# A graph layer's closing LayerNorm, its statistics, roots and scalings dealt out anew among ScalarE, GpSimd and VectorE

**Profile.** One profiled execution on the slowest core, in us unless ns is written; L12 is line 12 of the kernel. 1 busy time (PEld: TensorE's weight loads), 2 busy tenths in 40 slices (PEclk: granted clock), 3 DMA queues, 4 the chain that ended last, 5 costly groups with the idle time before them and its releaser, 6 DMA issues.

```text
span 712.9 us, 13034 instructions
## 1 busy us (share of the span) xinstructions
PE 554.8 (78%) x2823; PEld 400.6 (56%) x2823; DVE 513.0 (72%) x1450; ACT 350.6 (49%) x1177; POOL 412.3 (58%) x465
## 2 busy tenths in 40 slices
PE   8989999994477777878887678787777778778560
PEld 6989999992245544545555455454544555545340
DVE  5956232112469888878899877888889898798885
ACT  5544445544035464535655536454554555645432
POOL 0000100004777777777777777777777777777892
PEclk9999999997559999999999999999999999999895
DMA  7168869965757675667666776676766677654113
GB/s 209 33 261 327 314 244 333 350 237 168 190 144 191 189 198 156 191 189 193 186 164 197 194 190 183 163 196 187 199 174 173 190 194 198 186 160 118 25 50 132
DMA packets 76259, 134.97 MB, mean 189 GB/s; under 512 B 43752, under 2 KB 50957, under 8 KB 73010
## 3 DMA queue, kind: packets, MB, share of 16 engines
q1 hardware_dynamic: 56052, 76.94, 33.5%
q0 software_dynamic: 19168, 55.52, 29.7%
q10 hardware_dynamic: 960, 1.67, 0.7%
HBM read 100.97 MB, written 33.11 MB: 188 GB/s over the span
## 4 chain that ended last, share of the span: by engine, by line
POOL 31%; issue 25%; PE 20%; DMA 11%; DVE 8%; POOLq 2%; ACT 1%; DVEq 0%; ACTq 0%; SPq 0%
POOL G L550 31%; PE psH L615 13%; DMA G<-table,idx 8%; PE psE L615 4%; PE psH L772 3%; POOLq L546 2%; DVE prod L1004 1%; DVE M L1346 1%; DVE wsc L1015 1%; DMA Wf<-in_WT 1%; DMA attn_b<-in_attn_dst 1%; DVE st L1390 1%; DVE accW L1365 1%; PE psE L740 0%; DVE ohT L1263 0%
## 5 line engine op out<-in xcount | busy, mean ns | idle before, releaser
L550 POOL DMA_INDIRECT G<-table,idx x392 | 374.2, 954 | 203.4 <-issue 112.1
L772 PE MATMUL psH<-M,onehot 128*128 128x264 f32 x880 | 254.9, 419 | 69.0 <-DVE M L1346 67.2
L772 PEld LDWEIGHTS psH<-M,onehot 128*128 128x128 f32 x880 | 164.2, 201 | 119.8 <-issue 54.6
L887 ACT ACTIVATE apart<-iota_f,negslot 128x128 f32<-128x128 f32 x440 | 151.9, 393 | 6.7 <-DMA table<-hbuf 3.0
L1346 DVE TENSOR_TENSOR M<-G,psH 128x528 f32<-128x528 f32 x220 | 151.5, 696 | 0.8 <-PE psH L763 0.8
L1365 DVE TENSOR_TENSOR accW<-psH,accW 128x264 f32 x220 | 94.6, 430 | 33.0 <-PE psH L772 24.3
L895 ACT ACTIVATE onehot<-apart 128x256 f32<-128x256 f32 x220 | 88.1, 401 | 5.0 <-PE psH L772 5.0
L927 ACT COPY ssx<-G 128x16 f32 x220 | 29.8, 204 | 106.6 <-POOLq L541 90.0
L724 PE MATMUL psX<-ohT,sdw 128*64 128x256 bf16 x660 | 62.2, 295 | 15.4 <-DMA sdw<-sdst_d 11.3
L615 PE MATMUL psH<-WSl,xh 128*128 128x448 f32 x192 | 70.8, 369 | 0.3 <-DVE WSl L992 0.2
L615 PE MATMUL psH<-WSh,xh 128*128 128x448 f32 x192 | 70.7, 368 | 0.1
(11 more groups left out here) (189 smaller groups left out, 594.2 us busy)
## 6 DMA issues: line engine op xcount, KB each, us to landing
table<-hbuf SPq DMA_DIRECT2D x22, 1088.0 KB, 5.6
drow<-dst_d SPq DMA_DIRECT2D x22, 640.0 KB, 5.9
sdw<-sdst_d SPq DMA_DIRECT2D x220, 48.0 KB
typ<-typ_d SPq DMA_DIRECT2D x44, 160.0 KB, 5.8
G<-table,idx POOLq DMA_INDIRECT x392
msk<-mask_d SPq DMA_DIRECT2D x22, 160.0 KB
xres<-in_x SPq DMA_DIRECT2D x6, 512.0 KB
xf<-in_xT SPq DMA_DIRECT2D x4, 640.0 KB, 7.1
```

The source lines that it names most:

```text
L550: nc.gpsimd.indirect_dma_start(G[:, g % RING, t, :], None, table, bass.IndirectOffsetOnAxis(ap=idx[:, g, t:t + 1], axis=0)).then_inc(gath[ ...
L772: mm = nc.tensor.matmul(psP[s % 2][:, 0:ROW], onehot[:, s % HOTS, t, :], M[:, s % MSGS, t, :], start=t == 0, stop=t == T - 1)
L887: a_ = nc.scalar.activation(apart[:, s % 2, t, :], iota_f[:, :], ACT.Abs, bias=negslot[:, s, t:t + 1])
```

**Starting point.**

| what | us |
| --- | --- |
| kernel before, median of 3 | 716.09 |
| the profiled execution | 714.49 |
| its span, first to last instruction | 712.9 |
| gathers end (last issue on GpSimd) | 661.85 |
| GpSimd begins with the first piece | 664.80 |
| difference ready (`dif`) | 674.36 |
| last of the ten merges ends | 695.00 |
| VectorE's root by shifts and Newton steps | 701.00 to 703.65 |
| last store issued on the sync queue | 707.05 to 708.10 |

**Reference program.**

```python
h_all = einsum('nf,rof->rno', x, W)                    # 8 relations
scores = leaky(h_src . attn_src + h_dst . attn_dst)    # slope 0.2, per edge and head
amax = maximum(segment_max(scores, dst), 0)
w = exp(scores - amax[dst])
w = w / (segment_sum(w, dst) + 1e-12)[dst]
y = segment_sum(h_src * w, dst)                        # 3125 x 256
x = layernorm(x + y, eps=1e-05)
```

**Patch.** ScalarE takes sums and sums of squares of blocks 0 to 9 (two passes of `activation` with an accumulated output, each pass waiting for the one before), three blocks ahead of the last batch's `weights`, three ahead of the last one-hot, four behind it; VectorE keeps the statistics of the other fifteen, eight in the steps and seven behind them. GpSimd makes the roots of 6, 7 and 5 blocks instead of three times 5, handles the first two blocks of its first piece before it reports the last three groups as arrived, and scales blocks 13 to 17. The last piece's root on VectorE starts from ScalarE's square root and has one Newton step instead of three from a shifted integer. In the last batch the rise of the maximum (`rise`, `ohB`, `riseD`) is computed behind the difference, not ahead of it. ScalarE scales 0 to 12 and 18 to 21 (stored in two halves), VectorE 22 to 24 instead of 21 to 24.

```diff
@@ -59,12 +59,12 @@
 OP, OT, OE, OG = 125, 4, 500, 100
 
 PARTS = [(0, 5), (5, 5), (10, 5), (15, 3), (18, 3), (21, 2), (23, 2)]
-FINAL = 15
-OUTS = [(0, 5), (5, 5), (10, 5)]
-BY_ACT, BY_POOL, BY_DVE = (15, 4), (19, 2), (21, 4)
-CHAIN, LATE = 6, 8
-MAGIC = 0x5F3759DF
-NEWTON = 3
+FINAL = 18
+OUTS = [(0, 6), (6, 7), (13, 5)]
+BY_ACT, BY_DVE = (18, 4), (22, 3)
+ACT_STATS = 10
+ACT_PARTS = [(0, 3), (3, 6), (6, 10)]
+CHAIN, LATE, SOON = 6, 8, 2
 assert LANES * 2 == GROUPS and NB * B == STEPS and FULL == LANES - 1 and OP * OT == OE and OE * OG == E
 
 
...
@@ -250,6 +252,7 @@
         psAB = psC[0:H, 0:2 * B].rearrange("p (s k) -> p s k", k=2)
         psLR = psC[0:BH, 32:32 + 2 * B].rearrange("p (k s) -> p k s", k=2)
         psAl = psC[:, 64:64 + H]
+        alpha_of = lambda b: alpha[:, :] if b < NB - 1 else psC[:, 80:80 + H]
         pair = lambda q: psD[q % 2][:, 0:GE]
 
 
...
@@ -453,15 +455,15 @@
             def store_out(w0, n):
                 sp.dma_start(out[w0 * P:(w0 + n) * P, :].rearrange("(w p) f -> p w f", p=P), xres[:, w0:w0 + n, :]).then_inc(o_st, 16)
 
-            for w0, n in OUTS:
+            for w0, n in OUTS[0:2]:
                 sp.wait_ge(o_act, w0 + n)
                 store_out(w0, n)
+            sp.wait_ge(o_pool, OUTS[2][1])
+            store_out(*OUTS[2])
             sp.wait_ge(o_dve, BY_DVE[1])
             store_out(BY_DVE[0], BY_DVE[1] - 1)
             for lo, hi in ((0, TAIL_SPRAY), (TAIL_SPRAY, TAIL)):
                 sp.dma_start(out[(WINDOWS - 1) * P + lo:(WINDOWS - 1) * P + hi, :], xres[lo:hi, WINDOWS - 1, :]).then_inc(o_st, 16)
-            sp.wait_ge(o_pool, BY_POOL[1])
-            store_out(*BY_POOL)
             sp.wait_ge(o_st, 16 * (len(OUTS) + 5))
 
 
@@ -521,6 +523,8 @@
             pool.nop(nofuse=True).then_inc(edges_ok, 1)
 
 
+            nc.gpsimd.memset(neghalf[:, :], -0.5).then_inc(consts, 1)
+            nc.gpsimd.memset(epsc[:, :], LN_EPS).then_inc(consts, 1)
             pool.wait_ge(rec_out, 16)
             pool.wait_ge(gcol_made, 1)
             pool.nop(nofuse=True)
@@ -551,13 +555,11 @@
                                                  bass.IndirectOffsetOnAxis(ap=idx[:, g, t:t + 1], axis=0)).then_inc(gath[g % FLIGHT], 16)
                 if g >= BEHIND:
                     arrived(g - BEHIND)
-            for g in range(GROUPS - BEHIND, GROUPS):
-                arrived(g)
-
-
-            def normalise(c):
+
+            def normalise(c, lo=0, hi=WINDOWS):
 
                 w0, n = PARTS[c]
+                w0, n = w0 + lo, min(n, hi) - lo
                 pool.wait_ge(rd_made, c + 1)
                 for w in range(w0, w0 + n):
                     a = accW[:, w, :, 0:D]
@@ -571,27 +573,32 @@
 
                 w0, n = OUTS[c]
                 ws = slice(w0, w0 + n)
-                pool.wait_ge(mv_made, w0 + n)
-                nc.gpsimd.tensor_scalar(vare[:, ws], mv[:, ws, 1], 1.0, LN_EPS, ALU.mult, ALU.add).then_inc(var_made, 1)
-                nc.gpsimd.tensor_scalar(nmean[:, ws], mv[:, ws, 0], -1.0, 0.0, ALU.mult, ALU.add).then_inc(var_made, 1)
-                pool.wait_ge(var_made, 2 * c + 2)
-                nc.gpsimd.tensor_tensor(rstd[:, ws], vare[:, ws], neghalf[:, ws], ALU.pow).then_inc(pow_made, 1)
-                pool.wait_ge(pow_made, c + 1)
+                if w0 < ACT_STATS:
+                    pool.wait_ge(part_made, 2 * min(w0 + n, ACT_STATS) + c + 2)
+                if w0 + n > ACT_STATS:
+                    pool.wait_ge(mv_made, w0 + n - ACT_STATS)
+                nc.gpsimd.tensor_scalar(vare[:, ws], mv[:, ws, 1], 1.0, LN_EPS, ALU.mult, ALU.add).then_inc(pow_steps, 1)
+                nc.gpsimd.tensor_scalar(nmean[:, ws], mv[:, ws, 0], -1.0, 0.0, ALU.mult, ALU.add).then_inc(pow_steps, 1)
+                pool.wait_ge(pow_steps, 3 * c + 2)
+                nc.gpsimd.tensor_tensor(rstd[:, ws], vare[:, ws], neghalf[:, ws], ALU.pow).then_inc(pow_steps, 1)
+                pool.wait_ge(pow_steps, 3 * c + 3)
                 nc.gpsimd.tensor_tensor(shift[:, ws], nmean[:, ws], rstd[:, ws], ALU.mult).then_inc(dev_made, 1)
 
-            nc.gpsimd.memset(neghalf[:, :], -0.5).then_inc(neghalf_set, 1)
-            pool.wait_ge(neghalf_set, 1)
-            normalise(0)
+            normalise(0, 0, SOON)
+            for g in range(GROUPS - BEHIND, GROUPS):
+                arrived(g)
+            pool.wait_ge(consts, 6)
+            normalise(0, SOON, PARTS[0][1])
             normalise(1)
+            normalise(2)
             roots(0)
-            normalise(2)
             normalise(3)
             roots(1)
             normalise(4)
             normalise(5)
             roots(2)
-            pool.wait_ge(shift_made, 1)
-            for w in range(BY_POOL[0], BY_POOL[0] + BY_POOL[1]):
+            pool.wait_ge(dev_made, len(OUTS))
+            for w in range(OUTS[2][0], OUTS[2][0] + OUTS[2][1]):
                 nc.gpsimd.tensor_scalar(xres[:, w, :], xres[:, w, :], rstd[:, w:w + 1], shift[:, w:w + 1], ALU.mult, ALU.add).then_inc(o_pool, 1)
 
 
@@ -904,7 +911,7 @@
                 act.wait_ge(al_mm, b + 1)
                 if b >= 1:
                     act.wait_ge(acc_scaled, b)
-                nc.scalar.activation(alpha[:, :], psAl, ACT.Exp, scale=-1.0).then_inc(al_made, 1)
+                nc.scalar.activation(alpha_of(b), psAl, ACT.Exp, scale=-1.0).then_inc(al_made, 1)
 
             def weights(b):
                 act.wait_ge(dif_made, b + 1)
@@ -926,6 +933,20 @@
                     slot = nc.scalar.snap(s_regs[i], min_val=0, max_val=RING - 1)
                     c_ = nc.scalar.copy(ssx[:, :, i * H:(i + 1) * H], G[:, ds(slot, 1), :, ROW:TROW].rearrange("p a t c -> p (a t) c"))
                 c_.then_inc(ssx_made, 1)
+
+            def act_statistics(c):
+
+                w0, w1 = ACT_PARTS[c]
+                act.wait_ge(ysum_made, w1)
+                act.wait_ge(z_mm, NB)
+                for w in range(w0, w1):
+                    if w:
+                        act.wait_ge(part_made, 2 * w + c)
+                    nc.scalar.activation(msd[:, 0, :], xres[:, w, :], ACT.Identity, scale=1.0 / (16 * F), accum_out=part[:, w:w + 1]).then_inc(part_made, 1)
+                    act.wait_ge(part_made, 2 * w + c + 1)
+                    nc.scalar.activation(msd[:, 1, :], xres[:, w, :], ACT.Square, bias=part[:, w:w + 1], scale=-1.0 / 16, accum_out=mv[:, w, 1:2]).then_inc(part_made, 1)
+                act.wait_ge(part_made, 2 * w1 + c)
+                nc.scalar.activation(mv[:, w0:w1, 0], part[:, w0:w1], ACT.Identity, scale=16.0).then_inc(part_made, 1)
 
             for s_, n in stored(WINDOWS):
                 act.wait_ge(s_, n)
@@ -948,12 +969,16 @@
                             scores_of(b, 6, B)
                         if i == 6:
                             keep_logits(b)
+                        if b == NB - 1 and i == 9:
+                            act_statistics(0)
                         if i == 9:
                             weights(b)
                     if b >= 1:
                         if i == 1:
                             rises(b - 1)
                         s = (b - 1) * B + i + AHEAD
+                        if s == STEPS - 1:
+                            act_statistics(1)
                         if s + 1 < STEPS:
                             distances(s + 1)
                         if s < STEPS:
@@ -963,14 +988,19 @@
                 for w in range(w0, w0 + n):
                     nc.scalar.activation(xres[:, w, :], xres[:, w, :], ACT.Identity, bias=shift[:, w:w + 1], scale=rstd[:, w:w + 1]).then_inc(o_act, 1)
 
-            for c, (w0, n) in enumerate(OUTS):
+            act_statistics(2)
+            act.wait_ge(consts, 7)
+            nc.scalar.activation(dev[:, 0:1], epsc[:, :], ACT.Sqrt)
+            for c, (w0, n) in enumerate(OUTS[0:2]):
                 act.wait_ge(dev_made, c + 1)
                 finish(w0, n)
+            act.wait_ge(mv_made, WINDOWS - ACT_STATS)
+            nc.scalar.activation(dev[:, FINAL:WINDOWS], mv[:, FINAL:WINDOWS, 1], ACT.Sqrt, bias=epsc[:, 0:1]).then_inc(sqrt_made, 1)
             act.wait_ge(shift_made, 1)
             finish(*BY_ACT)
-            w0, n = BY_ACT
-            act.wait_ge(o_act, w0 + n)
-            act.dma_start(out[w0 * P:(w0 + n) * P, :].rearrange("(w p) f -> p w f", p=P), xres[:, w0:w0 + n, :]).then_inc(o_st, 16)
+            for w0, n in ((BY_ACT[0], 2), (BY_ACT[0] + 2, 2)):
+                act.wait_ge(o_act, OUTS[1][0] + OUTS[1][1] + w0 + n - BY_ACT[0])
+                act.dma_start(out[w0 * P:(w0 + n) * P, :].rearrange("(w p) f -> p w f", p=P), xres[:, w0:w0 + n, :]).then_inc(o_st, 16)
 
 
         @block.vector
@@ -1300,12 +1330,19 @@
                     dve.wait_ge(open_kept, b)
                 v.tensor_tensor_scan(o[:, 0, 2:12], lcomb[:, bs], psAB[:, :, 1], o[:, 0, 1:2], ALU.mult, ALU.max).then_inc(open_made, 1)
```

(86 more changed lines are left out.)

**After the run.** New time over old: 0.9952, so close to no change.

The changed kernel took 713.48 us (median of 6 runs, 710.99 to 714.98), the kernel before in the same comparison 716.20 us (715.17 to 718.14). The ratio is 0.9952, with a 95% interval of 0.9932 to 0.9972: faster by 2.0 to 4.9 us. The forecast of 714.2 us, with a range of 712.0 to 716.6, holds for the time.

A forecast was written before the change was run, and what follows sets the result against it. GpSimd's issues were to bind until the gathers end, then VectorE, and GpSimd after the last merge. The shift 1.65 us earlier plus 0.3 for one store less made about 1.9 us: 714.2 us, range 712.0 to 716.6.

The forecast's parts named there:

- the step that carried it: From VectorE's last shift to the end: the shift 1.65 us earlier was to carry over into the kernel's time.
- VectorE would start its messages earlier: Ahead of the first message: five statistics go and the rise moves late, yet the message comes only about 1 us earlier.
- a block of ScalarE's statistics 1.3 us: ScalarE before the exponential: 0.65 us a pass, 1.3 a block, 4.1 for three, eating most of 4.33 us idle.
- GpSimd would wait for ScalarE's sixth block: GpSimd after the early two blocks: 2.5 us ahead, but waiting for ScalarE's sixth block until about 683.
- its last piece rather than VectorE's merges would then pace VectorE: After the last merge, near 693.4, GpSimd binds and ends its last piece near 697.5.
- The last addition of that piece: End of GpSimd's last piece: near 697.5, against 696.93 before.
- the last shift would come 1.65 us earlier: VectorE's last root: after seven statistics and the short root the shift is there at 702.0 against 703.65.
- The 1.4 us for the short root: VectorE's last root, behind seven statistics of 3.1 us: 1.4 us instead of 2.65.
- the forecast's main term: VectorE's last shift at 702.0 against 703.65, entering the sum for the whole kernel as 1.65 us.
- 0.3 us for one store less to issue: Behind ScalarE's scaling, at the end: the sync queue has one late store less to issue, worth 0.3 us.
- The rival: ScalarE's blocks cost 1.6 us or more, delaying exponential and GpSimd; shift at 704, time 717.0; chance of slower 0.13.

**Why the time was held and the reasoning was not.**

The main cause of the gain is that GpSimd's last operation ends earlier. In all eight kernels profiled GpSimd's closing drain ended 7.60 to 7.61 us behind GpSimd's last operation, and the span ended 0.23 to 0.24 us behind the later of two moments: the end of that drain (in six of them, the kernel before and the changed one among these) or the receipt of the last store (in two). Before the change that operation was the scaling of two blocks with VectorE's last root; it ended 44.12 us behind the start of the last gather's issue. After the change GpSimd scales five blocks with a root of its own and is done at 41.23. That is 2.89 us, and the end of the span came 2.88 us earlier. An idle memset on GpSimd, put behind the last scalings of the changed kernel, took the gain away again: the end came 2.54 us later, at the same moment of the last store's receipt, and the time was 0.9993 of the kernel before (0.9982 to 1.0005). Taking GpSimd's two last scalings from the kernel before, and changing nothing else but who scales and stores them, gave 0.9968 (0.9953 to 0.9983).

That the forecast's time, 714.2 us, held against 713.48 is luck: the step that carried it, from VectorE's last shift to the end, failed, and what came of GpSimd's earlier end made up for it.

Point by point (moments are compared as distances from the last gather's issue, which came 0.62 us earlier in the profiled execution of the changed kernel):

- That VectorE would start its messages earlier was right, and too small: forecast about 1 us, measured 1.89. The forecast gave a block of ScalarE's statistics 1.3 us, so that three would eat most of the idle time ahead of the exponential. A block took 1.17 us, with the read of the accumulator (0.19 us) in it twice; the three still held the exponential 0.5 us behind the difference.
- That GpSimd would wait for ScalarE's sixth block, and that its last piece rather than VectorE's merges would then pace VectorE, was right: VectorE waited 1.20 us for it. The last addition of that piece was forecast 0.57 us later than before and came 0.28 us later (36.31 against 36.03).
- That the last shift would come 1.65 us earlier was near: 1.31. The 1.4 us for the short root was too little, it took 1.93 (699.79 to 701.72). That the end would follow this shift was wrong, and it is the step that failed. With the long root (a shifted integer and three Newton steps) put back into the changed kernel the shift came 1.69 us later and the end 0.07 us, so the forecast's main term hung on a moment that had slack in the changed kernel. In the old dealing of the last blocks (which engine scales which of them, with whose root) it had none, since GpSimd's last scalings waited for it: with the whole change but the new dealing, shift and end both came 1.88 us earlier than before. What the forecast overlooked is that the change takes GpSimd, and with it the end, off the shift.
- Behind the shift the forecast saw only ScalarE's scaling and the sync queue, and gave 0.3 us for one store less to issue. The distance from the shift to the end shrank by 1.57 us (9.21 to 7.64). The forecast had read the stores' last stretch as the end of the program, when the kernel before kept its sync queue waiting 1.8 us more after the last receipt. This term was too small by 1.27 us and the one before it too large by 0.34, and only so did their sum, 1.9 us, come near the measured 2.7 (2.88 in the traces).
- The rival, that ScalarE's blocks cost 1.6 us or more and the time is 717.0, did not come to pass, but part of its mechanism is seen: GpSimd's first root did wait 1.0 us for ScalarE, and behind it GpSimd did not wait again. With the rise put back ahead of the difference, the first message and that root came 1.21 us later and the end 1.31.

What each part is worth, from the traces: the new dealing of the last blocks, alone on the kernel before, gave 1.73 us of the 2.88; taken from the changed kernel it cost 1.01. The late rise, taken from the changed kernel, cost 1.31. The short root is worth 0.07 there. Each figure is the difference of two single executions. The parts aren't additive, since with the old dealing GpSimd's last operation waits for the shift and with the new one it doesn't: the rest of the change moved that operation by 1.89 us with the old dealing (44.12 to 42.23) and by 1.15 with the new one (42.38 to 41.23). With the new dealing alone the drain and the last receipt also come within 0.02 us of each other (49.98 and 50.00), so that nothing more could have been won from GpSimd alone. ScalarE's statistics and GpSimd's two early blocks were not undone each by itself, and their shares stay open. So does the reason for the 7.6 us: all runs had the same gathers ahead, and none varied them.

The Trainium skill, "VectorE: DVE Perf Modes", section "The DRAIN you can't avoid", tells the pipeline's drain from those of a program's start and end, and gives the latter about 12 ns on all five engines. Of the drains on this kernel's closing line only the sync engine's, 13 ns, is near that; ScalarE's took 153 ns, VectorE's 1827 and GpSimd's 8932 ns before the change, GpSimd's 7707 ns beside a memset of 100 ns, and for these the measurement decides.

**What to carry to other kernels.**

Before costing a change at a kernel's end, read the instructions of its closing line and every wait of the sync queue behind the last store: where a wait of more than the 0.2 us seen here in the two kernels that the stores ended is left after the receipt, the end belongs to an engine's drain and not to the data. Where the end of GpSimd's drain (7.6 us behind its last operation in these kernels; read it in the trace of another) lies behind the last receipt, as here before the change, GpSimd should be given its last work early and none that waits for the final result, even if another engine must then do more. A forecast with the right size isn't evidence for its path; here it took the one part it relied on most, put back alone, to see that it was worth 0.07 us.

**What the runs showed of the hardware.**

GpSimd's closing drain ended 7.598 to 7.614 us behind its last operation, whether that was a scaling of 128x256, a product of 128x5 or a memset of one column.

Small VectorE operations can get slow beside GpSimd's wide ones. In the changed kernel with the long root, GpSimd scaled until 704.07, and the steps of the root read (timeline of VectorE):

```profile
703.06 0.50 DVE L1441 TENSOR_SCALAR rstd<-half 128x7 int32<-128x7 int32 x1
703.59 0.49 DVE L1444 SCALAR_TENSOR_TENSOR newt<-rstd,vare 128x7 f32<-128x7 f32 x1
704.12 0.17 DVE L1446 TENSOR_TENSOR newt<-newt,rstd 128x7 f32<-128x7 f32 x1
...
704.52 0.17 DVE L1444 SCALAR_TENSOR_TENSOR newt<-rstd,vare 128x7 f32<-128x7 f32 x1
```

The same step takes 0.49 us while GpSimd works and 0.17 when it has stopped. Not every step is slowed: the first of this root, an addition of 128x7 at 702.32, took 0.17 us beside the same scalings. A wide one can suffer as well: the division of the last piece took 0.66 us in the kernel before, where GpSimd was then in a power of 128x5, and 1.18 us in the changed one, beside GpSimd's own divisions:

```profile
693.21 1.18 DVE L1425 TENSOR_TENSOR accW<-accW,rden 128x512 f32<-128x512 f32 x1
693.24 1.63 POOL L566 TENSOR_TENSOR accW<-accW,rden 128x256 f32<-128x256 f32 x2
```

The loss does not always fall on VectorE. In the changed kernel with the long root, where nothing differs at this place, VectorE's division took 0.69 us and GpSimd's two 2.14, against 1.19 in the kernel before:

```profile
695.67 0.69 DVE L1428 TENSOR_TENSOR accW<-accW,rden 128x512 f32<-128x512 f32 x1
695.72 2.14 POOL L569 TENSOR_TENSOR accW<-accW,rden 128x256 f32<-128x256 f32 x2
```

Slow steps are also why the shift came 0.57 us earlier when the last blocks were dealt back: GpSimd was through with its two scalings, and every step of the short root took 0.17 to 0.22 us, against 0.41 and 0.50 for two of them in the changed kernel. The Trainium skill, "GPSIMD Engine Reference", section "Specifications", says that GpSimd shares its interfaces to SBUF with VectorE and contends with VectorE's instructions that have two SBUF inputs or run in a two-port mode. The divisions, with two SBUF inputs, agree (1.18 against 0.66 us on VectorE, 2.14 against 1.19 on GpSimd). The integer step of 128x7 has one input; whether it met the other condition no run here tells.
